# The order of the attention steps of a three-stage transformer kernel, written anew

## The diff under test

The string `STEPS` is written anew and now holds three kinds more: `T` (`o_turn`), `J` (`o_proj`) and `n` (`o_norm`), the output projection and norm of the second half of the rows. Their places were counted from a point of the list before (5, 11, 16 and 26 steps behind it); `o_rows` is now the last step. The score bank of each `st` and `max` is read from a second string, `BANKS`: banks 4 and 5 for the first 110, then banks 4, 5, 0 and 2 in turn for the last 42. Before, it was the bank whose last use was oldest, of 4 and 5, and of 4, 5, 0 and 2 from the first one behind the last tile on (banks 0 and 2 are tile banks, so that their first use waits for the last tile's maximum).

```diff
-BEHIND = ((5, "o_turn"), (11, "o_proj"), (16, "o_norm"), (26, "o_rows"))
...
 STEPS = (
-    "ttttttwtwttwtwtwttwtwtwttwtwtwtxtwtwtmwttwtwtwttwtwtwststswstxssktstspsktstmwtkptptptsststsstskpttssptktssptxp"
-    "ktmtpptttsstzsststspssttssppstststsstppptxststspmtsstptksstpststpkstsstkstsppststszststppptsxstztmstspppststst"
-    "sstppstststssktpppstststksstskpptstxtstttstsppmsttsttsttspptststttstsxttspssttttsppmsttsttsttkstssppxkppmsszss"
-    "skspppssszsssppssssppsssssppsssspkpssspkpsskssppssskspppsksszsskspppsksszsssppkpkppz")
+    "ttttttwtwttwtwtwttwtwtwttwtwtwtxtwtwtmwttwtwtwttwtwtwststswstxksstpmststkstpkptsstptsstwstksstpptstspkttsptx"
+    "ktmtptptztsstsstsspststspststspststspststsppxststszkmtsstppststksppkststsppststsppststspststszststsppsxtstspst"
+    "stmpkststsppssppkssttkspppststszststsppststspststtsppxtststttsttspststtppkmsttsttstttspxsktstttpkststttsttsppt"
+    "ststpsxsszssppmsssspppmssssppssssskpppskssssskpppsksssppsssszkssskssTpppksssJssszpkppknppz")
+BANKS = (
+    "01010101010101010101010101010101010101010101010101010101010101010101010101010101010101010101010101010101010101"
+    "012301230123012301230123012301230123012301")
...
     for kind in STEPS:
...
         if kind in "sm":
-            if not todo["t"] and len(bank_use) == len(SCORE_BANKS):
-                bank_use.update((late, 0) for late in LATE_BANKS)
-            to = min(bank_use, key=lambda k: bank_use[k])
+            to = (SCORE_BANKS + LATE_BANKS)[int(BANKS[takings])]
             takings += 1
...
-    early = max(n for n, step in enumerate(steps) if step[0] == "max" or step == ("zt", LAST_OF[1], 0)) + 1
-    for behind, what in reversed(BEHIND):
-        steps.insert(early + behind, (what, 1, 0))
+    steps.append(("o_rows", 1, 0))
     return steps, bank_of
```

More of the change, by code:

```diff
@@ L125 @@
 STEPS = (
-    "ttttttwtwttwtwtwttwtwtwttwtwtwtxtwtwtmwttwtwtwttwtwtwststswstxssktstspsktstmwtkptptptsststsstskpttssptktssptxp"
-    "ktmtpptttsstzsststspssttssppstststsstppptxststspmtsstptksstpststpkstsstkstsppststszststppptsxstztmstspppststst"
-    "sstppstststssktpppstststksstskpptstxtstttstsppmsttsttsttspptststttstsxttspssttttsppmsttsttsttkstssppxkppmsszss"
-    "skspppssszsssppssssppsssssppsssspkpssspkpsskssppssskspppsksszsskspppsksszsssppkpkppz")
+    "ttttttwtwttwtwtwttwtwtwttwtwtwtxtwtwtmwttwtwtwttwtwtwststswstxstksstpmststkstpkptsstptsstwstksstpptstspkttsptx"
+    "ktmtptptztsstsstsspststspststspststspststsppxststszkmtsstppststksppkststsppststsppststspststszststsppsxtstspst"
+    "stmpkststsppssppkssttkspppststszststsppststspststtsppxtststttsttspststtppkmsttsttstttspxsktstttpkststttsttsppt"
+    "ststpsxsszssppmsssspppmssssppssssskpppskssssskpppsksssppssszkssskTpppksssJssszpkppknppz")
+BANKS = (
+    "01010101010101010101010101010101010101010101010101010101010101010101010101010101010101010101010101010101010101"
+    "012301230123012301230123012301230123012301")
 def attention_plan():
-    names = {"t": "tile", "s": "st", "p": "pv", "m": "max", "x": "split", "k": "hide", "z": "zt", "w": "warm"}
+    names = {"t": "tile", "s": "st", "p": "pv", "m": "max", "x": "split", "k": "hide", "z": "zt",
+             "T": "o_turn", "J": "o_proj", "n": "o_norm"}
     todo = {"t": [(u, a) for u in range(len(UNITS)) for a in range(TILES)],
@@ L138, in attention_plan @@
             "k": [(e, 0) for e in range(len(ORDER)) if diagonals(e)]}
+    for kind in "TJn":
+        todo[kind] = [(1, 0)]
     for kind in "mxz":
         todo[kind] = [(u, 0) for u in range(len(UNITS))]
-    steps, bank_use, bank_of, takings = [], {n: 0 for n in SCORE_BANKS}, {}, 0
+    steps, bank_use, bank_of, takings = [], {n: 0 for n in SCORE_BANKS + LATE_BANKS}, {}, 0
     for kind in STEPS:
```

## The program it belongs to

```python
x = x + 0.5 * ffn(layernorm(x))   # picks 127 rows by a router, attends among them, MLP
x = x + attn(layernorm(x))        # this stage is what the change touches
x = x + 0.5 * ffn(layernorm(x))

def attn(x):
    q, k, v = rope(x @ Wq.T + bq), rope(x @ Wk.T + bk), x @ Wv.T + bv
    scores = q @ k.T / sqrt(8)                 # 16 heads, 1024 x 1024, causal
    return softmax(scores) @ v @ Wo.T + bo
```

## The kernel as it stood

| what | us |
|---|---|
| median of three runs | 253.63 |
| the profiled execution's own time | 253.96 |
| its span in the trace (slowest core) | 252.2 |
| VectorE busy | 179.0 |
| TensorE busy (matmul) | 224.1 |
| ScalarE busy | 132.6 |
| VectorE: 128 row maxima of score tiles | 89.1 |
| ScalarE: 144 exponentials | 78.0 |
| GpSimd: 32 diagonals hidden | 19.8 |

### Its profile

How to read it: one execution, slowest core, us unless ns; L and a number is a source line. 1 busy time by engine, 2 the same in 40 slices (tenths; PEclk the granted TensorE clock), 3 DMA queues, 4 the chain that set the end, 5 groups by cost and what they waited for, 6 DMA issues and landing times.

```text
span 252.2 us, 4985 instructions; the slowest of 8 cores (247.2 to 252.2 us)
## 1 busy us (share of the span) xinstructions
PE 224.1 (89%) x1783; PEld 118.1 (47%) x1783; DVE 179.0 (71%) x599; ACT 132.6 (53%) x303; POOL 68.6 (27%) x135
## 2 busy tenths in 40 slices
PE   6858999888939999989999999989999949789995
PEld 2428867633514333333335444434445626368672
DVE  7997695467839999999899999881100345886943
ACT  3720494243320175457576658873999913203932
POOL 5882550034560151400130014013115240105000
PEclk9995999999976999999999999997999986999999
DMA  3971000000354414130010100000000000000000
GB/s 98 312 225 42 1 1 3 0 0 23 113 148 165 138 42 105 41 116 31 5 47 0 53 0 4 2 3 3 2 3 3 0 0 3 0 0 4 1 3 21
DMA packets 6774, 11.08 MB, mean 44 GB/s; under 512 B 2172, under 2 KB 4572, under 8 KB 6493
## 3 DMA queue, kind: packets, MB, share of 16 engines
q1 hardware_dynamic: 6749, 10.76, 13.8%
HBM read 8.86 MB, written 1.70 MB: 42 GB/s over the span
## 4 chain that ended last, share of the span: by engine, by line
PE 57%; DVE 16%; ACT 9%; issue 7%; DMA 4%; POOL 3%; SPq 2%; DVEq 0%
PE psum L1062 38%; PE psum L1375 13%; DVE parts_cmp L651 4%; ACT shared L945 4%; DVE hidden L857 3%; ACT shared L1024 3%; DVE slots_t L671 2%; DMA rb<-in_rb 2%; DMA q<-qk_parts 1%; PE psum L1385 1%; POOL rstd L510 1%; PE psum L1150 1%; DVE mx L857 1%; DVE stats L622 1%; DMA qk_parts<-parts_cmp 1%
## 5 line engine op out<-in xcount | busy, mean ns | idle before, releaser
L857 DVE CUSTOM_DVE_ANT_0 hidden<-psum,diagmask 128x128 bf16<-128x128 f32 (+7 forms) x128 | 89.1, 754 | 9.0 <-PE psum L1062 7.5
L1024 ACT ACTIVATE shared<-psum 128x512 f32<-128x512 f32 x144 | 78.0, 608 | 26.6 <-PE psum L1062 25.5
L1062 PE MATMUL psum<-k,q 72*128 72x512 bf16 (+1 forms) x192 | 50.0, 338 | 6.0 <-DMA q<-qk_parts 4.2
L1062 PE MATMUL psum<-q,k 75*128 75x512 bf16 (+2 forms) x192 | 47.7, 328 | 1.9 <-DVE mx L857 1.3
L1375 PE MATMUL psum<-shared,v 128*32 128x256 f32 (+1 forms) x640 | 41.0, 377 | 2.7 <-POOL shared L582 2.7
L1062 PE MATMUL psum<-ones 128*128 128x512 bf16 x123 | 38.5, 425 | 2.1 <-DVE ones L785 2.1
L582 POOL TENSOR_SCALAR_AFFINE_SELECT shared<-shared 128x512 f32<-128x512 f32 x32 | 19.8, 635 | 53.0 <-ACT shared L1024 52.8
L1062 PEld LDWEIGHTS psum<-k,q 72*128 72x128 bf16 x192 | 15.8, 100 | 29.6 <-DVE mx L857 16.2
L1062 PEld LDWEIGHTS psum<-q,k 75*128 75x128 bf16 x192 | 16.2, 97 | 26.2 <-ACT shared L1024 14.1
L1375 PEld LDWEIGHTS psum<-shared,v 128*32 128x32 f32 x640 | 16.8, 111 | 19.8 <-issue 10.6
L868 DVE RECIPROCAL zrec<-psum 128x16 f32<-128x16 f32 x8 | 2.0, 256 | 27.0 <-PE psum L1385 27.0
(11 more groups left out here) (198 smaller groups left out, 315.5 us busy)
## 6 DMA issues: line engine op xcount, KB each, us to landing
k<-qk_parts SPq DMA_DIRECT2D x24, 96.0 KB
q<-qk_parts SPq DMA_DIRECT2D x24, 96.0 KB
qk_parts<-parts_cmp SPq DMA_DIRECT2D x12, 128.0 KB, 2.9
masks<-in_masks SPq DMA_DIRECT2D x1, 1024.0 KB, 7.4
rope_c<-in_rope SPq DMA_DIRECT2D x1, 1024.0 KB
xa<-in_x SPq DMA_DIRECT2D x2, 256.0 KB, 2.9
fw<-in_fw SPq DMA_DIRECT2D x2, 256.0 KB, 6.2
fwo<-in_fwo SPq DMA_DIRECT2D x1, 256.0 KB, 6.1
```

Source lines behind the costliest of these rows:

```text
L857: V.tensor_tensor_reduce(out=junk_v[:, x % 3, 0:n], in0=psum[:, first_bank:first_bank + (n + 511) // 512].rearrange("p a c -> p (a c)")[:, ...
L1024: A.activation(p_buf[:, e % CHUNKS_KEPT, n * m:n * m + n, 0:512 // n], bank(BANK_OF["st", e, m][0]).rearrange("p (j q) -> p j q", j=n), AC ...
L1062: return M.matmul(out, w, m, start=start, stop=stop)
```

## A guess before measuring

VectorE was taken to bound attention up to the last tile, ScalarE's exponentials behind it. Savings of 3.8, 0.8 and 2.5 us (7.1 us) less 1.8 us gave 5.3 us less: 248.3 us, range 245.5 to 251.8 us.

## On the chip

Change in run time: -3.3%.

The kernel after took 245.49 us (median of four runs, 244.62 to 245.57), the kernel before beside it 253.78 us; the ratio is 0.9668, with a 95% interval of 0.9624 to 0.9712. The change saves 8.3 us where 5.3 us were forecast. The profiled execution took 244.62 us, its slowest core (core 0) spans 242.9 us; before it was core 7 with 252.2 us. These two profiled executions differ by 9.3 us, 1 us more than the medians do.

What follows compares the result with a forecast made beforehand.

Steps and rivals of the forecast that it cites:

- the three places of the gain: Less ScalarE work behind the last tile (3.8 us), a shorter wait there (0.8 us), a shorter gap at the end (2.5 us).
- The norm's wait: At the attention's end GpSimd's norm delays the last hidings; putting it behind them was to save 2.5 us.
- The wait for the last tile: First score behind the last tile waits 1.25 us for its maximum; four more turns of banks 4 and 5 save about 0.8 us.
- The moved work: Behind the last tile ScalarE loses seven exponentials and one evacuation, less one added shift: 3.8 us less.
- evacuations and shifts: ScalarE behind the last tile: one 0.60 us evacuation fewer, one shift more at about 0.3 us.
- The price in front of the border: Before the last tile, at about 170.8 us, work pushed forward leaves VectorE empty now and then: 1.8 us lost.
- The strongest way to the other side: TensorE really full before the last tile: tiles 5 to 7 us later, late norm, 255.5 us; 0.05 for slower.

## Afterwards

### Why the prediction was wrong in size

The direction and the three places of the gain were right; the measured 245.49 us lies just below the range of 245.5 to 251.8 us, and the gain was 8.3 us instead of 5.3 us. The main cause of the gain is that TensorE no longer stands still at two places near the end of the attention, and so keeps its full clock behind them: moving one step (GpSimd's norm of the second half of the rows) behind the last hiding of a diagonal, with all else as before, took the kernel from 253.7 to 249.3 us, and taking the late score banks four takings later as well brought it to 247.0 us, which is 6.7 of the 8.3 us. In the new order the norm's place weighs as much: with the norm in front of the last two hidings and the old bank rule the kernel took 249.2 us, and with the norm behind them, nothing else different, 245.1 us.

- **The norm's wait was forecast as 2.5 us and is worth 4.4 us.** The prediction priced the idle time (4.36 us to 1.9 us between the last exponential and the last evacuation, measured 1.94 us) and took the stretch behind it as unchanged. This is the step that failed most: behind a wait of 2.7 us TensorE's clock fell to half on all eight cores of the kernel before, and the turns, transposes and idle matmuls behind the list, on the path to the end, ran at half speed. Filling the same wait with eleven idle matmuls, without shortening it, took 1.5 us off. In one execution two cores with the same wait differed by 3.55 us over the next steps because the clock fell on one only. The trace of before had shown it: a turn of four took 1.11 us there and 0.60 to 0.66 us elsewhere. With the norm alone moved the gap fell by 2.4 us, to 1.95 us, as priced; the other 2.0 us of the 4.4 us are what the clock had cost.
- **The wait for the last tile was forecast as 0.8 us and is worth 1.9 us**, for the same reason: it lasted 1.25 us, and the 32 value matmuls behind it took 3.46 us on the slowest core, against 1.93 us on the one core of that execution that kept its clock. The prediction put its end down to the new bank choice, with four more turns of the old banks ahead of the first tile bank. That reading was wrong: only two scores behind the last tile take the old banks, and with the old bank rule put back into the new order the kernel took 245.1 us, no more than with the new one. The new order already has a value step in front of the first score that takes a tile bank (a wait of 0.3 us).
- **The moved work was forecast as 3.8 us less for ScalarE and measured 5.0 us less.** The count was wrong: 40 exponentials stand behind the last tile and not 43. The string as printed in the diff has three `s` too many there, and a count of it gives 43. The exponentials alone fell by 5.2 us; evacuations and shifts, forecast as 0.3 us less, took 0.2 us more.
- **The price in front of the border was forecast as 1.8 us and is 3.7 us** (from the first tile's maximum to the last, mean of eight cores: 95.1 us and 98.8 us). The mechanism was right: VectorE runs dry between tiles of long rows. Its waits for TensorE from 84 us on (us in all, times, longest), first before (up to 176 us), then after (up to 174 us, with the longest one of the timeline):

```profile
DVE hidden L857 <- PE psum L1062: 3.6, 10, 0.7
```

```profile
DVE hidden L858 <- PE psum L1063: 7.4, 14, 2.5
...
149.41 1.22 DVE L858 CUSTOM_DVE_ANT_0 hidden<-psum,diagmask 128x1024 bf16<-128x1024 f32 x1 [2.50 <-PE psum L1063]
```

So moving work across the border nets 5.0 - 3.7 = 1.3 us, where 2.0 us were forecast, and close to the 1.5 us between the kernel after and the kernel before with only the two waits mended. The two errors on this item nearly cancel; what remains of the miss is the two waits, which brought 6.7 us together and not 3.3 us.

- **The strongest way to the other side**, a TensorE so full before the border that the tiles are delayed by 5 to 7 us and a late norm that holds the rows, did not come. The tiles were delayed by 3.7 us, and the norm was done in time: the transposition that needs it (`weight_rows`) started right behind the last turn, 0.49 us after its start.

The parts don't add up to the whole: the new order without the norm's new place took 249.2 us, 4.3 us less than before, and the two single edits together 6.7 us. Order and bank edit remove the same wait at the last tile; whether that is all of the overlap is not shown.

The Trainium skill, page "TensorE: Matmul & The Clock Gate", section "Part 1: The HAM clock gate", says that the gate is set "based on how busy the PE has been recently". The traces agree: the clock stayed at 1.00 on all eight cores behind the filled wait and fell to 0.50 behind the same wait unfilled. The page, in the same section, also says that what the gate watches runs freely and does not start with the kernel. Two cores of one execution with the same wait, of which one lost the clock and one did not, fit this; no run here tests it by itself.

### What to carry to other kernels

When every engine walks one list, look for an engine whose step waits long for data while ready work of other engines' paths stands behind it in the list; moving that one step was worth 4.4 us here, more than half of a whole new order. Price a wait of TensorE with the stretch behind it: compare the durations of equal groups behind the wait and elsewhere. And before gains of two edits are added, check whether both remove the same wait.

### What the runs showed of the hardware

Waits of TensorE of 1.25 us and of 2.7 to 2.9 us were followed by a stretch at half clock on some of the cores and not on others. The longer one did so on all eight cores in the kernel before, on four with the banks changed alone, on six in the new order with the norm put back. With a wait of 1.25 us behind the last tile the clock from 170 to 175 us was under 1.00 on seven of eight cores in the kernel before, on five of eight with the norm alone moved, and on five of eight with the later wait filled. Where that wait was 0.3 us or gone (both bank edits, the new order with either bank rule), the clock there was 1.00 on every core.

What the fall cost depended on where it came. From the value step behind the longer wait to the eight idle matmuls the cores took 5.9 us at full clock, and 7.1 to 9.4 us where the clock fell (7.1 and 8.3 us in the kernel before, 8.3 and 9.4 us with the banks changed alone, 7.2 and 8.3 us in the new order with the norm put back). Since the slowest core sets the time, the cost is near that of the worst case.
